# Low-rank merge of the o weights on VectorE, code blocks loaded first, and queued items moved inside a chunk

**Profiler page.** The page is one execution under the profiler, slowest core; times in us unless marked ns, Lnnn a source line. Parts: engine busy times, 40 slices in busy tenths (PEclk is TensorE's granted clock), DMA queues, the critical chain, the costliest instruction groups (busy, mean ns, idle before and its releaser), DMA issues.

```text
span 532.1 us, 7568 instructions
## 1 busy us (share of the span) xinstructions
PE 494.5 (93%) x2278; PEld 394.7 (74%) x2278; DVE 379.4 (71%) x716; ACT 293.9 (55%) x541; POOL 251.6 (47%) x252
## 2 busy tenths in 40 slices
PE   2968999788999999999999999899998899999995
PEld 0236678567888888888888888688886788888874
DVE  4888898666789789797987983577457966366442
ACT  6688856676666576666674742158487422332021
POOL 3357702465566576665674753147479410110001
PEclk9999999899999999999999999999999999999998
DMA  6575421243233333343333300740000000000011
GB/s 169 173 263 159 139 59 41 79 139 100 80 106 75 96 105 118 82 119 97 105 115 97 103 19 0 267 155 5 1 1 1 2 2 19 21 20 22 0 41 39
DMA packets 21415, 43.01 MB, mean 81 GB/s; under 512 B 3328, under 2 KB 3456, under 8 KB 21120
## 3 DMA queue, kind: packets, MB, share of 16 engines
q1 hardware_dynamic: 21152, 42.15, 25.6%
q0 software_dynamic: 224, 0.38, 0.3%
HBM read 40.42 MB, written 2.10 MB: 80 GB/s over the span
## 4 chain that ended last, share of the span: by engine, by line
PE 69%; ACT 3%; issue 3%; DVE 2%; POOL 0%; POOLq 0%; ACTq 0%; DVEq 0%
PE bank L996 62%; PE bank L1162 3%; PE bank L1009 2%; PE bank L1266 1%; ACT prob L957 1%; ACT pT_hi L780 1%; PE bank L1018 0%; DVE rmax L1480 0%; DVE pT_lo L1306 0%; ACT eb_hi L780 0%; ACT bank L785 0%; DVE rows L1413 0%; POOL gu_lo L740 0%; ACT v_hi L780 0%; PE bank L1025 0%
## 5 line engine op out<-in xcount | busy, mean ns | idle before, releaser
L718 POOL TENSOR_TENSOR wf<-value,scale 128x512 f32<-128x512 f32 x50 | 64.5, 1290 | 93.1 <-DVE value L1338 93.1
L996 PE MATMUL bank<-x_hi,gu_hi 128*128 128x512 f32 x224 | 89.9, 401 | 1.7 <-POOL gu_lo L740 1.7
L996 PE MATMUL bank<-x_lo,gu_hi 128*128 128x512 f32 x224 | 88.2, 394 | 0.0
L996 PE MATMUL bank<-x_hi,gu_lo 128*128 128x512 f32 x224 | 88.1, 393 | 0.0
L763 POOL TENSOR_TENSOR rstd<-veps,neg_half 128x1 f32<-128x1 f32 x32 | 17.6, 549 | 121.8 <-issue 110.5
L785 ACT ACTIVATE bank<-code 128x512 f32<-128x512 int32 x124 | 68.7, 587 | 0.0
L1316 DVE SCALAR_TENSOR_TENSOR low<-bent,bank 128x512 f32<-128x512 f32 x62 | 42.5, 685 | 24.0 <-ACT bank L785 19.4
L746 POOL TENSOR_TENSOR h_lo<-act_f,h_hi 128x512 fp32r<-128x512 f32 x28 | 36.3, 1297 | 31.7 <-ACT h_hi L780 31.7
L1413 DVE SCALAR_TENSOR_TENSOR rows<-bank,rows 128x512 f32<-128x512 f32 x48 | 33.0, 688 | 24.7 <-PE bank L996 24.3
L996 PEld LDWEIGHTS bank<-x_hi,gu_hi 128*128 128x128 f32 x224 | 42.6, 190 | 9.9 <-issue 2.1
L996 PEld LDWEIGHTS bank<-x_hi,gu_lo 128*128 128x128 f32 x224 | 42.5, 190 | 9.1
(11 more groups left out here) (198 smaller groups left out, 1172.7 us busy)
## 6 DMA issues: line engine op xcount, KB each, us to landing
code<-codes SPq DMA_DIRECT2D x62, 256.0 KB, 2.7
scale<-scales SPq DMA_DIRECT2D x100, 128.0 KB, 3.0
xs<-xT SPq DMA_DIRECT2D x2, 1024.0 KB, 5.6
ea_raw<-ex_A SPq DMA_DIRECT2D x1, 2048.0 KB, 9.9
eb_raw<-ex_B SPq DMA_DIRECT2D x1, 2048.0 KB, 7.5
out<-rows SPq DMA_DIRECT2D x8, 256.0 KB, 2.0
bgu_raw<-loB_gu SPq DMA_DIRECT2D x1, 896.0 KB, 4.7
wqkv_raw<-w_qkv SPq DMA_DIRECT2D x1, 768.0 KB, 4.3
```

The costliest lines, as they stand in the source:

```text
L718: pool.tensor_tensor(w, v, scale[:, i % RING_CODES, :], ALU.mult).then_inc(scaled_done, 1)
L996: last = nc.tensor.matmul(ps, a, b, start=start and i == 0 and n == 0, stop=stop and i == len(terms) - 1 and n == 2)
```

**Old kernel.**

| what | value |
|---|---|
| median of 3 runs | 532.95 us |
| profiled execution, span | 532.1 us |
| TensorE busy, over the span | 494.5 us (93%) |
| VectorE busy | 379.4 us (71%) |
| ScalarE busy | 293.9 us (55%) |
| GpSimd busy | 251.6 us (47%) |

**Task.**

```python
def _dequant(codes, scales):            # NF4 table, block 64
    w = NF4[codes].reshape(O, I // BLOCK, BLOCK) * scales[:, :, None]
    return w.reshape(O, I)
def _lin_lora(x, W, A, B):
    return x @ W.T + (x @ A.T) @ B.T
q, k, v = (_lin_lora(x, W, A, B) for ...)      # three projections
attn = (q + k + v) / 3.0
o = _lin_lora(attn, Wo, Ao, Bo)
x1 = x + o
...                                     # gate, up, down with SiLU; FFN layer; attention; experts
```

**Change tried.** There are three parts. The loads of the first three code blocks are issued ahead of the loads that broadcast scales. For the o chunks, TensorE only forms the low-rank term (four products, one PSUM bank each); VectorE adds it to the dequantized chunk in SBUF (`omerge`), ScalarE copies the high part and GpSimd subtracts it for the low part (`osplit`); the sum with the identity on TensorE goes. In `vector_order`, items that are due in the first half of a chunk are put between `mid` and `clip`, no longer behind `clip`. In that half, VectorE's items are `omerge` and the remainder of the summed q, k and v weights (`acc`).

```diff
@@ def half(c, part):
+        for x in due:
+            x[0] -= 1
         if part == 0:
-            order.extend([("mid", c), ("clip", c)])
+            order.append(("mid", c))
+            while due and due[0][0] <= 0:
+                order.append(due.pop(0)[1])
+            order.append(("clip", c))
         else:
...
             order.append(("out", c))
-        for x in due:
-            x[0] -= 1
-        while due and due[0][0] <= 0:
-            order.append(due.pop(0)[1])
+            while due and due[0][0] <= 0:
+                order.append(due.pop(0)[1])
         if part == 1:
             if c[0] == "o":
+                due.append([3, ("omerge", c[1])])
+                due.append([4, ("osplit", c[1])])
+            elif c[0] == "v":
                 due.append([3, ("acc", c[1])])
-            elif c[0] == "v":
-                due.append([3, ("acc", KT + c[1])])
                 due.append([6, ("m1", c[1])])
@@ sync
+            for j in range(RING_CODES):
+                sp.dma_start(code[:, j, :], codes[j]).then_inc(codes_in[j], 16)
             for j, c in enumerate(CHUNKS):
...
-                sp.dma_start(code[:, s, :], codes[j]).then_inc(codes_in[s], 16)
+                    sp.dma_start(code[:, s, :], codes[j]).then_inc(codes_in[s], 16)
@@ gpsimd
+                elif kind == "osplit":
+                    k = item[1]
+                    pool.wait_ge(ohi_done, k + 1)
+                    pool.tensor_tensor(wo_lo[:, k, :], wf[:, CHUNKS.index(("o", k)) % RING_W, :],
+                                       wo_hi[:, k, :].bitcast(F32), ALU.subtract).then_inc(olo_done, 1)
@@ scalar
+                elif kind == "osplit":
+                    k = item[1]
+                    act.wait_ge(olora_added, k + 1)
+                    copy(wo_hi[:, k, :], wf[:, CHUNKS.index(("o", k)) % RING_W, :], ohi_done)
@@ tensor
             for k in range(KT):
-                nc.tensor.matmul(mm_ps[k][:, :], la_o[:, k * P:(k + 1) * P], lb_o[:, :], start=True, stop=False)
-                pe.wait_ge(gain_set, 3)
-                pe.wait_ge(scaled_done, CHUNKS.index(("o", k)) + 1)
-                nc.tensor.matmul(mm_ps[k][:, :], unit_eye[:, :], wf[:, CHUNKS.index(("o", k)) % RING_W, :],
-                                 start=False, stop=True).then_inc(acc_ready, 1)
+                nc.tensor.matmul(mm_ps[k][:, :], la_o[:, k * P:(k + 1) * P], lb_o[:, :], start=True, stop=True)\
+                    .then_inc(olora_ready, 1)
@@ vector
+                elif kind == "omerge":
+                    k = item[1]
+                    w = wf[:, CHUNKS.index(("o", k)) % RING_W, :]
+                    weight_wait(dve, ("o", k))
+                    dve.wait_ge(olora_ready, k + 1)
+                    nc.vector.scalar_tensor_tensor(w, w, 1.0 / GAIN, mm_ps[k][:, :], ALU.mult, ALU.add)\
+                        .then_inc(olora_added, 1)
```

More of the change, by code:

```diff
@@ L189, in vector_order @@
     due.clear()
-    order += [("acc", 2 * KT - 1), ("bprep", 0), ("bprep", 1), ("m1", KT - 1)]
+    order += [("acc", KT - 1), ("bprep", 0), ("bprep", 1), ("m1", KT - 1)]
     half(("u", 0), 0)
@@ L477, in build @@
         eye_mid = sem("eye_mid")
+        olora_ready = sem("olora_ready")
+        olora_added = sem("olora_added")
+        ohi_done = sem("ohi_done")
+        olo_done = sem("olo_done")
         acc_ready = sem("acc_ready")
@@ L591, in weight_wait @@
             engine.wait_ge(scaled_done, CHUNKS.index(c) + 1)
[L593 to L600, removed]
         def dest(c):
@@ L707, in _ @@
                         if before[0] == "o":
-                            pool.wait_ge(acc_ready, before[1] + 1)
+                            pool.wait_ge(olo_done, before[1] + 1)
                         elif before[0] == "q":
@@ L711, in _ @@
                         elif before[0] in "kv":
-                            pool.wait_ge(acc_ready, KT + before[1] + 1)
+                            pool.wait_ge(acc_ready, before[1] + 1)
                         else:
@@ L817, in _ @@
                         nc.scalar.activation(to[:, :], ident[:, :], ACT.Copy, scale=factor).then_inc(gain_set, 1)
+                elif kind == "osplit":
+                    k = item[1]
+                    act.wait_ge(olora_added, k + 1)
+                    copy(wo_hi[:, k, :], wf[:, CHUNKS.index(("o", k)) % RING_W, :], ohi_done)
                 elif kind == "acc":
-                    a = item[1]
-                    act.wait_ge(acc_ready, a + 1)
-                    copy(acc_dest(a)[0], acc_bank(a)[:, :], acchi_done)
+                    i = item[1]
+                    act.wait_ge(acc_ready, i + 1)
+                    copy(wq_hi[:, i, :], acc_ps[:, :], acchi_done)
                 elif kind == "split":
@@ L828, in _ @@
                     if c[0] in "gu" and c[1] == 1:
-                        act.wait_ge(acc_ready, 2 * KT)
+                        act.wait_ge(acc_ready, KT)
                     if c[0] in "gu" and c[1] >= RING_GU:
@@ L1036, in _ @@
             for k in range(KT):
-                nc.tensor.matmul(mm_ps[k][:, :], la_o[:, k * P:(k + 1) * P], lb_o[:, :], start=True, stop=False)
-                pe.wait_ge(gain_set, 3)
-                pe.wait_ge(scaled_done, CHUNKS.index(("o", k)) + 1)
-                nc.tensor.matmul(mm_ps[k][:, :], unit_eye[:, :], wf[:, CHUNKS.index(("o", k)) % RING_W, :],
-                                 start=False, stop=True).then_inc(acc_ready, 1)
+                nc.tensor.matmul(mm_ps[k][:, :], la_o[:, k * P:(k + 1) * P], lb_o[:, :], start=True, stop=True)\
+                    .then_inc(olora_ready, 1)
+            pe.wait_ge(gain_set, 3)
             for i in range(KT):
@@ L1057, in _ @@
                 if i:
-                    if i == 1:
-                        pe.wait_ge(acchi_done, KT)
-                        pe.wait_ge(acclo_done, KT)
                     pe.wait_ge(xhi_done, i)
@@ L1064, in _ @@
                     partial(i - 1, 1)
-                pe.wait_ge(acchi_done, KT + i + 1)
-                pe.wait_ge(acclo_done, KT + i + 1)
+                if i == 0:
+                    pe.wait_ge(olora_added, KT)
+                    pe.wait_ge(ohi_done, KT)
+                    pe.wait_ge(olo_done, KT)
+                pe.wait_ge(acchi_done, i + 1)
+                pe.wait_ge(acclo_done, i + 1)
                 product(acc_ps[:, :], [(wq_hi[:, i, k * P:(k + 1) * P], wq_lo[:, i, k * P:(k + 1) * P],
@@ L1339, in _ @@
                                                    low[:, j % 2, :], ALU.add, ALU.max).then_inc(value_done, 1)
+                elif kind == "omerge":
[5 more added lines that the diff above has]
+                        .then_inc(olora_added, 1)
                 elif kind == "acc":
[L1341 to L1344, removed]
+                    i = item[1]
+                    dve.wait_ge(acchi_done, i + 1)
+                    rest(wq_lo[:, i, :], acc_ps[:, :], wq_hi[:, i, :], acclo_done)
                 elif kind == "merge":
```

**Effect.** Faster: a run takes 0.69% less time than it did.

| what | before | after |
|---|---|---|
| median of 10 runs each, run in turn | 533.82 us | 530.87 us |
| profiled execution, span | 532.1 us | 528.9 us |
| TensorE busy | 494.5 us (93%) | 485.9 us (92%) |
| GpSimd busy | 251.6 us (47%) | 256.5 us (48%) |

The ratio of the times, with the runs set beside each other, is 0.9931 (95% interval 0.9908 to 0.9954): 533.82 x 0.0069 = 3.7 us faster, 2.5 to 4.9. The two medians by themselves are 2.95 us apart, which lies in that interval too. The forecast was 528.5 us beside a time before of 532.95, a ratio of 0.9917, and lies in that interval; the measured time lies in its range.

The account below looks back on a forecast made before the run. It took TensorE to pace the first four weight chunks at 4.01 us each; 3.2 us from pace plus 1.4 us from codes gave 4.6, less about 0.4 for held clips: net 4.2 to 4.5 us, 528.5 us predicted, range 526.4 to 531.2.

Parts of the forecast that it names:

- The bound and the main cause: First four weight chunks: TensorE paces them at 4.01 us each; taking the sum off it gains 3.2 us in all.
- The early codes: Start of the kernel: with three code blocks loaded first, ScalarE's waits of 0.45 and 0.96 us go, 1.4 us.
- A chunk with an extra operation: VectorE, first four chunks: each then costs 3.20 us, as a later one does, a gain of about 0.8 us each.
- The sum at the first sums of k and v: First sums of k and v: gains in pace and codes together make 4.6 us.
- Held clips: VectorE, three places: wq_lo ahead of the clip lets a late acc bank hold it, about 0.4 us lost together.
- The lead is kept to the end: After the first k and v sums: TensorE is nearly always busy to about 92 us, so the lead stays.
- The strongest way to end slower: Low-rank loads land some 2 us after 10.19, first merge blocks VectorE's clip, pace gain lost: 535 us; slower by over 1%: 0.04.

**Why the prediction was right, and where its terms were off.**

**The bound and the main cause.** It was said that TensorE paced the first four chunks at 4.0 us each with an identity sum that ScalarE, and then VectorE, had to wait for. Removing that sum is the main cause of the 3.7 us (ratio 0.9931): with the early codes and the new places in the list but the sums left on TensorE, TensorE still took 4.0 us a chunk and the kernel was not faster (1.0023, interval 0.9994 to 1.0052); it differs from the full change in the sums and the merge alone. With the sums gone, four chunks took 12.13 us instead of 15.78. The removal is needed, but it is not enough by itself: with the merge on VectorE alone, codes and list as before, four chunks took 13.0 us and TensorE's first product of wo and wq came 2.2 us earlier, yet the time was not measurably better (0.9993, 0.9964 to 1.0021). With the merge and the early codes the ratio was 0.9966 (0.9934 to 0.9998), which the times don't separate from that of the full change.

**The early codes, put at 1.4 us.** With three code blocks loaded first, the third chunk started 1.9 us earlier (10.38, against 12.24). But this is no term to be added by itself: with TensorE still pacing, a start 1.15 us earlier had shrunk to 0.18 us at the seventh chunk. And ScalarE's waits for codes did not go, they moved: 0.93, 0.86 and 1.11 us at three later blocks.

**A chunk with an extra operation, put at 3.20 us.** With the queued items left behind VectorE's clip it is 3.25 us, so the size held for that placement. With the merge between mid and clip, two operations of which the second needs the first, it is 3.03 us, as the merge fills the 0.19 us by which a dependent operation starts later than an independent one (0.79 and 0.60 us). The prediction took that part of the change for a cost only; it was worth 0.9 us over four chunks. The term was mis-sized: 0.8 us a chunk was forecast and 0.9 measured, and of these 0.2 come from the placement.

**The sum at the first sums of k and v, put at 4.6 us.** The seventh chunk started 5.5 us earlier. TensorE added the first v chunk at 28.72 us instead of 33.70, 5.0 us earlier, and its first product of wo and wq, which needs that sum, started at 32.10 us instead of 37.12. Four traces that run the same code up to the seventh chunk scatter by up to 1.1 us in this start (32.02 to 33.10).

**Held clips, put at 0.4 us.** The remainder of each summed weight now stands ahead of a clip and can hold it. No such cost is seen: a round of TensorE at a granted clock of 1.00 took 9.70 us with these remainders ahead of the clip and 9.70 us with them put back behind it. The times at a mean clock of 0.993 or more were equal too (529.7 us both), though not run side by side.

**"The lead is kept to the end."** This is the step that missed: in the profile of the full change the lead was 5.5 us at the seventh chunk, 4.7 at TensorE's first restart and 3.2 at the end. The reason given was that TensorE is nearly always busy from there up to about 92 us. In the profile before it was busy for only 9.0 of the 12 us from 34 to 46. The step holds while the clock holds: with only the remainders of the summed weights put back behind the clip, profiled at the same mean clock as before (0.993), TensorE's three next rounds came 4.57 to 4.58 us earlier and the span ended 4.3 us earlier. In the profile of the full change TensorE sat idle for 3.19 us, its granted clock fell to 0.50 shortly after the restart, and the lead shrank from 4.7 to 3.6 us within one round. Over all eight traces that round took 9.70 to 9.73 us where the clock read 1.00 and 10.82 to 11.35 us where it fell. The prediction had no term for what waiting does to TensorE's clock. The Trainium skill, "TensorE: Matmul & The Clock Gate", in "What's actually happening", says that the clock starts low, that activity raises it, and that how much runs low changes from run to run of one kernel. The traces agree on the last point: of the twelve matmuls of the first product of wo and wq none took the longer 0.63 to 0.77 us a record in the full change, and all twelve did in the kernel with ten added products behind it, whose code is the same up to there.

**How much of the agreement is luck.** Both gains of the sum were larger than forecast (3.65 us of pace instead of 3.2, and 1.9 us for the codes instead of 1.4), and the loss on the way to the end was not foreseen. That 4.2 to 4.5 us were forecast and 3.7 came is in part two misses that cancel. The interval of the 3.7 us, 2.5 to 4.9, is too wide to say that the time fell short of the forecast at all.

**The strongest way to end slower** was that the low-rank loads land 2 us later. They landed at 8.84 us, against 10.19, and the first merge waited for nothing. The Trainium skill, "DMA: Bandwidth & Descriptors", in "Issuing engines are not separate DMA queues", says that transfers from different issuing engines share the same DMA engines and interleave. No run here tests that alone; these loads, issued by GpSimd in the same order, landed anywhere between 8.84 and 10.30 us in the six kernels whose first code blocks SyncE loads ahead of the scales, and at 9.65 and 10.19 us in the two with the old order, so the earlier landing can't be put down to the change.

**What stays open.** How often the clock falls in each kernel can't be settled from ten runs: five of ten runs after had a mean of 0.993 or more, and 21 of 50 before. Nor is it shown which of the waits brings it on. Of five traces with 1.50 to 1.51 us of idle time before TensorE's restart the clock fell in two (the merge alone, and the full change with the gate and up loads later) and stayed up in three (the kernel before, the merge with early codes, and the remainders put back behind the clip). With ten products added behind the first product none of ten runs had the mean clock 0.987 that four of ten had without them, which supports idle time as the reason. In the profile after, a further 0.4 us of lead was lost at 89.60 us, where VectorE's clip waited 0.48 us; why is open, and a wait of the same kind (0.51 us) stands at 33.01 us in the profile before.

**What to carry to other kernels.**

When one engine paces a chain that other engines do, shortening anything else there shows nothing: here code blocks loaded earlier, with the new places in the list, were worth nothing before the pacing sum was gone, and the early loads 1.3 us of lead once it was (3.5 us with the merge, 2.2 for the merge alone; one trace each). Put an independent operation between two dependent ones on VectorE before counting it as a cost. And when TensorE is relieved, ask what its idle time does to its clock, and compare runs at the same mean clock and run side by side: here one kernel varied by 5 us, more than the whole change is worth.

**What the runs showed of the hardware that was not expected.**

- The mean granted clock goes with most of the spread of the full change: 528.75 to 530.95 us at 0.993 to 0.996, 531.69 to 533.58 us at 0.987. It isn't so for every kernel: with ten products added on TensorE, runs at 0.995 took 528.67 and 532.09 us, and at 0.990 they took 531.10 and 532.24.
- The first product of wo and wq ran with 0.39 us a record from its start in two traces (the full change, and the one with the sums left on TensorE) and began with 0.63 us in the six others, while the granted clock read 1.00 in all. At the start of a program the clock in the records and the rate of the products don't say the same.
- On VectorE an operation of 128x512 that depends on the one in front starts 0.79 us behind it, one that doesn't 0.60 us.
